# Eight pairs of feed-forward units by seven Strassen products, in a gated cross-attention block

### What is the reference?

```python
x = x + tanh(g_xattn[0]) * xattn(layernorm(x), ctx, Wq, bq, Wk, bk)   # softmax(query key^T) mixes layernorm(x)
def ffn(x, gate_w, up_w, gate_s, up_s, down_w, down_s):               # x: (4, 512, 512), 1408 hidden columns
    g = einsum('th,ih->ti', x, gate_w) * gate_s
    u = einsum('th,ih->ti', x, up_w) * up_s
    return einsum('ti,hi->th', silu(g) * u, down_w) * down_s
x = x + tanh(g_ffn[0]) * ffn(layernorm(x), ...)
```

### Which lines change?

In batches 2 and 3 the units 1 to 8 go through gate and up by pairs. The gate and up weights of a unit are cut into four blocks (two halves of the inputs, gate or up), the rows into four (two halves of the inputs, two halves of the rows), and the eight block products are replaced by Strassen's seven (in Winograd's form, with sums of blocks). Each product is a bank of two halves of 256 columns, one for each unit of the pair. VectorE makes the sums of the products, the four sums of weight blocks for eight units, and the four sums of row blocks for batches 2 and 3, which are split into two pieces and transposed like the rows. The downs of batches 2 and 3 run three units behind the gates. In the attention stage `mix_scale` moves from after `mean_scale` of the next batch to before the first `x1` of its own, and the statistics of batch 1's rows are made in two halves around `turned_lo_half` of the last batch.

```diff
+        def pair_of(n):
+            b, i = n // NU, n % NU
+            if b in PAIRED and 1 <= i <= 2 * PAIRS:
+                return (b - PAIRED[0]) * PAIRS + (i - 1) // 2
+            return None
+
+        def singles_to(n):
+            return sum(pair_of(m) is None for m in range(n + 1))
+
+        def steps():
+            n = 1
+            while n <= LAST:
+                yield n, pair_of(n)
+                n += 1 if pair_of(n) is None else 2
...
+            def product(n, bank, weight, which, blk):
+                for j in range(2):
+                    for k in range(2):
+                        for ap in (HI, LO):
+                            last = MM(sc[:, bank, j * H:(j + 1) * H], weight(n + j, which, k),
+                                      rows16[n // NU][:, ap, blk, :, k, :],
+                                      start=(j == 0 and k == 0 and ap == HI), stop=(j == 1 and k == 1 and ap == LO))
+                return last
+
+            def pair(n, p):
+                b = n // NU
+                pe.wait_ge(rows_in, (b + 1) * TURN)
+                if p > 0:
+                    pe.wait_ge(gate_right_kept, p)
+                product(n, 2, block_weight, 0, B11).then_inc(p1_done, 1)
+                down(n - 3, 0)
+                if p > 0:
+                    pe.wait_ge(up_right_kept, p)
+                product(n, 3, block_weight, 1, B21).then_inc(p2_done, 1)
+                down(n - 3, 1)
+                pe.wait_ge(sums_in, (b - PAIRED[0] + 1) * TURN)
+                pe.wait_ge(w_summed, 2 * SUMS)
+                if pair_of(n - 1) is None:
+                    pe.wait_ge(silu_done, n)
+                    pe.wait_ge(hidden_ready, n)
+                else:
+                    pe.wait_ge(up_left_kept, p)
+                    pe.wait_ge(u5_kept, p)
+                product(n, 0, sum_weight, 1, T2).then_inc(p6_done, 1)
+                down(n - 3, 2)
+                product(n, 1, sum_weight, 0, T1).then_inc(p5_done, 1)
+                down(n - 3, 3)
+                pe.wait_ge(p1_kept, p + 1)
+                product(n, 2, sum_weight, 3, B22).then_inc(p3_done, 1)
+                down(n - 2, 0)
+                pe.wait_ge(gate_left_kept, p + 1)
+                product(n, 3, sum_weight, 2, T3).then_inc(p7_done, 1)
+                down(n - 2, 1)
+                pe.wait_ge(u2_kept, p + 1)
+                product(n, 0, block_weight, 3, T4).then_inc(p4_done, 1)
+                down(n - 2, 2)
+                down(n - 2, 3)
...
+            for n, p in steps():
+                if p is not None:
+                    pair(n, p)
+                    continue
+                gate_up(n)
+                if n < LAG3 - 1 or n > LAG3:
+                    for t in range(T):
+                        down(n - (1 if n < LAG3 else 3), t)
+            last_downs()
...
+            def keep_p1(p):
+                act.wait_ge(p1_done, p + 1)
+                if p > 0:
+                    act.wait_ge(u2_kept, p)
+                A(p1, sc[:, 2, :], ACT.Copy).then_inc(p1_kept, 1)
+
+            def silu_pair(n, p):
+                act.wait_ge(gate_left_kept, p + 1)
+                act.wait_ge(gate_right_kept, p + 1)
+                act.wait_ge(hidden_ready, n)
+                for j in range(2):
+                    A(silu_out[:, (n + j) % 2, :], gate_sum[:, j, :, :].rearrange("p r c -> p (r c)"), ACT.Silu,
+                      scale=usc[:, GATE, (n + j) % NU:(n + j) % NU + 1]).then_inc(silu_done, 1)
...
+            def row_sums(b, which):
+                before = (b - PAIRED[0]) * SUMS
+                dve.wait_ge(normed, (b + 1) * T)
+                dve.wait_ge(sums_lo, 2 * (b - PAIRED[0]))
+                for n in which:
+                    if n == T1:
+                        add, sub = block_of_rows(0, RIGHT), block_of_rows(0, LEFT)
+                    if n == T3:
+                        add, sub = block_of_rows(1, RIGHT), block_of_rows(0, RIGHT)
+                    if n == T2:
+                        dve.wait_ge(t_summed, before + 1)
+                        add, sub = block_of_rows(1, RIGHT), T_sums[:, 0, :, :]
+                    if n == T4:
+                        dve.wait_ge(t_summed, before + 3)
+                        add, sub = block_of_rows(1, LEFT), T_sums[:, 1, :, :]
+                    V.tensor_tensor(T_sums[:, n - T1, :, :], add, sub, ALU.subtract).then_inc(t_summed, 1)
+
+            def row_sums_lo(b, h):
+                dve.wait_ge(sums_hi, 2 * (b - PAIRED[0]) + h + 1)
+                V.scalar_tensor_tensor(out=pieces[:, LO, T1 + 2 * h:T1 + 2 * h + 2, :, :], in0=T_sums[:, 2 * h:2 * h + 2, :, :],
+                                       scalar=ROWS, in1=pieces[:, HI, T1 + 2 * h:T1 + 2 * h + 2, :, :],
+                                       op0=ALU.mult, op1=ALU.subtract).then_inc(sums_lo, 1)
+
+            def weight_sums(g, which):
+                u = slice(1 + g * PAIRS, 1 + (g + 1) * PAIRS)
+                out = slice(g * PAIRS, (g + 1) * PAIRS)
+                gate0, gate1, up0, up1 = (W16[:, u, n * H:(n + 1) * H] for n in range(4))
+                s1_, s2_, s3_, s4_ = (W_sums[:, out, n, :] for n in range(SUMS))
+                before = g * SUMS
+                dve.wait_ge(w_hi, NU)
+                dve.wait_ge(w_checked, NU)
+                for n in which:
+                    if n == 1:
+                        V.tensor_tensor(s1_, up0, up1, ALU.add).then_inc(w_summed, 1)
+                    if n == 3:
+                        V.tensor_tensor(s3_, gate0, up0, ALU.subtract).then_inc(w_summed, 1)
+                    if n == 2:
+                        dve.wait_ge(w_summed, before + 1)
+                        V.tensor_tensor(s2_, s1_, gate0, ALU.subtract).then_inc(w_summed, 1)
+                    if n == 4:
+                        dve.wait_ge(w_summed, before + 3)
+                        V.tensor_tensor(s4_, gate1, s2_, ALU.subtract).then_inc(w_summed, 1)
...
                 inverse_sums(b + 1, 0, 2)
                 row_stats(b + 1, (0,))
                 inverse_sums(b + 1, 2, 2)
+                mix_scale(b)
                 if b == 0:
-                    mix_scale(0)
                     V.tensor_tensor(prod[:, 0, :], scales[:, GATE, :], scales[:, UP, :], ALU.mult).then_inc(prods, 1)
                     dve.wait_ge(prods, 1)
                     V.scalar_tensor_tensor(out=prod[:, 1, :], in0=prod[:, 0, :], scalar=1.0, in1=prod[:, 0, :],
...
                     V.tensor_scalar(bound[:, 0:1], sc[:, 2, 0:1], TINY, None, ALU.max).then_inc(bound_kept, 1)
-                mix_scale(b + 1)
                 x1(b, 3)
...
-            row_stats2(1)
+            row_stats2(1, (0, 1))
+            turned_lo_half(B - 1, 1)
+            row_stats2(1, (2, 3))
             variance2(1)
-            turned_lo_half(B - 1, 1)
+            mix_scale(B - 1)
             shift2(1)
...
+            def by_unit(bank):
+                return sc[:, bank, :].rearrange("p (j c) -> p j c", j=2)
+
+            def gate_left(n, p):
+                dve.wait_ge(p1_kept, p + 1)
+                dve.wait_ge(p2_done, p + 1)
+                dve.wait_ge(silu_done, n)
+                V.tensor_tensor(gate_sum[:, :, LEFT, :], p1.rearrange("p (j c) -> p j c", j=2), by_unit(3),
+                                ALU.add).then_inc(gate_left_kept, 1)
+
+            def u2(p):
+                dve.wait_ge(p6_done, p + 1)
+                V.tensor_tensor(gate_part[:, :, 1, :], p1.rearrange("p (j c) -> p j c", j=2), by_unit(0),
+                                ALU.add).then_inc(u2_kept, 1)
+
+            def u5(p):
+                dve.wait_ge(p5_done, p + 1)
+                dve.wait_ge(u2_kept, p + 1)
+                V.tensor_tensor(gate_part[:, :, 0, :], gate_part[:, :, 1, :], by_unit(1), ALU.add).then_inc(u5_kept, 1)
+
+            def gate_right(p):
+                dve.wait_ge(p3_done, p + 1)
+                dve.wait_ge(u5_kept, p + 1)
+                V.tensor_tensor(gate_sum[:, :, RIGHT, :], gate_part[:, :, 0, :], by_unit(2), ALU.add).then_inc(gate_right_kept, 1)
+
+            def up_right(n, p):
+                dve.wait_ge(p7_done, p + 1)
+                dve.wait_ge(hidden_ready, n)
+                V.tensor_tensor(up_sum[:, :, 1:3, :], gate_part, by_unit(3).unsqueeze(2).to_broadcast([P, 2, 2, H]),
+                                ALU.add).then_inc(up_right_kept, 1)
+
+            def up_left(p):
+                dve.wait_ge(p4_done, p + 1)
+                dve.wait_ge(up_right_kept, p + 1)
+                V.tensor_tensor(up_sum[:, :, LEFT, :], up_sum[:, :, 2, :], by_unit(0), ALU.add).then_inc(up_left_kept, 1)
+
+            def hidden_of_pair(n, j, p):
+                dve.wait_ge(silu_done, n + j + 1)
+                dve.wait_ge(up_left_kept, p + 1)
+                dve.wait_ge(hid_lo, n + j - 1)
+                V.scalar_tensor_tensor(out=hid[:, (n + j) % 2, :], in0=up_sum[:, j, 0:2, :].rearrange("p r c -> p (r c)"),
```

(242 more changed lines are left out.)

162 lines of the change are left out of this document (70 added, 92 removed).

### What does the profiler show before the change?

The page is one execution under the profiler, slowest core; times in us unless marked ns, Lnnn a source line. Parts: engine busy times, 40 slices in busy tenths (PEclk is TensorE's granted clock), DMA queues, the critical chain, the costliest instruction groups (busy, mean ns, idle before and its releaser), DMA issues.

```text
span 315.8 us, 3771 instructions
## 1 busy us (share of the span) xinstructions
PE 306.3 (97%) x1434; PEld 167.6 (53%) x1434; DVE 179.7 (57%) x299; ACT 148.9 (47%) x224; POOL 51.8 (16%) x49
## 2 busy tenths in 40 slices
PE   7999999899999999999999999999999999999992
PEld 6788887777744444444444444444444444444441
DVE  3889999999788747236623431754252253222354
ACT  4797478796467455432246343223643422222430
POOL 1355725162000000006010000601000042000020
PEclk9999999999999999999999999999999999999999
DMA  7914940640554790001201310030151003000003
GB/s 271 424 39 154 426 155 0 171 95 2 199 199 149 189 279 19 0 0 50 85 0 34 73 28 0 0 135 0 32 69 33 0 3 133 0 0 2 0 1 139
DMA packets 21957, 28.35 MB, mean 90 GB/s; under 512 B 17584, under 2 KB 17840, under 8 KB 20528
## 3 DMA queue, kind: packets, MB, share of 16 engines
q1 hardware_dynamic: 21648, 27.54, 27.9%
q10 hardware_dynamic: 288, 0.52, 0.4%
HBM read 19.67 MB, written 4.19 MB: 76 GB/s over the span
## 4 chain that ended last, share of the span: by engine, by line
PE 84%; DVE 11%; DMA 2%; issue 1%; POOL 1%; ACT 0%; SPq 0%; DVEq 0%
PE sc L345 47%; PE slot L350 23%; PE slot L332 7%; DMA craw<-ctxT 2%; DVE st L684 2%; DVE st L651 1%; PE slot L287 1%; DVE X L678 1%; DVE mixT L672 1%; PE slot L309 1%; PE sc L303 1%; PE sc L305 1%; PE sc L304 1%; PE sc L287 1%; DVE nb L666 1%
## 5 line engine op out<-in xcount | busy, mean ns | idle before, releaser
L345 PE MATMUL sc<-rows,W 128*128 128x512 f16 x704 | 158.8, 379 | 0.0
L345 PEld LDWEIGHTS sc<-rows,W 128*128 128x128 f16 x704 | 68.8, 98 | 82.9 <-issue 0.3
L350 PE MATMUL slot<-W,hid 128*128 128x512 f16 x346 | 81.6, 379 | 0.0
L791 DVE SCALAR_TENSOR_TENSOR work<-sc,usc,craw 128x512 f32<-128x512 f32 x44 | 33.0, 750 | 82.7 <-PE sc L345 75.5
L581 ACT ACTIVATE hid<-work 128x512 f16<-128x512 f32 x44 | 27.7, 629 | 79.0 <-DVE work L791 79.0
L350 PEld LDWEIGHTS slot<-W,hid 128*128 128x128 f16 x346 | 33.7, 98 | 40.8 <-DVE hid L796 0.4
L577 ACT ACTIVATE craw<-sc,usc 128x512 f32<-128x512 f32 x44 | 30.0, 683 | 48.1 <-PE sc L345 48.1
L796 DVE TENSOR_TENSOR hid<-work,hid 128x512 f16<-128x512 f32 x44 | 33.5, 761 | 29.9 <-ACT hid L581 29.9
L332 PE MATMUL slot<-mixT,xs 128*128 128x512 f32 x192 | 45.4, 393 | 0.2 <-DVE mixT L672 0.2
L959 POOL TENSOR_TENSOR xraw<-X,xraw 128x512 f32<-128x512 f32 x13 | 16.1, 1266 | 147.1 <-DVE xraw L836 147.0
L332 PEld LDWEIGHTS slot<-mixT,xs 128*128 128x128 f32 x192 | 35.6, 188 | 8.0 <-DVE mixT L672 0.9
(11 more groups left out here) (84 smaller groups left out, 194.3 us busy)
## 6 DMA issues: line engine op xcount, KB each, us to landing
wraw<-wu SPq DMA_DIRECT2D x11, 768.0 KB, 4.5
xraw<-xT SPq DMA_DIRECT2D x4, 1024.0 KB, 5.5
X<-x SPq DMA_DIRECT2D x4, 1024.0 KB, 10.2
out<-xraw SPq DMA_DIRECT2D x3, 1024.0 KB, 3.9
craw<-ctxT SPq DMA_DIRECT2D x3, 512.0 KB, 6.1
out<-xraw SPq DMA_DIRECT2D x3, 256.0 KB, 2.7
craw<-ctxT ACTq DMA_DIRECT2D x2, 256.0 KB, 4.2
work<-wqk SPq DMA_DIRECT2D x1, 256.0 KB, 3.6
```

The costliest lines, as they stand in the source:

```text
L345: last = MM(sc[:, m, :], gate_up_weight(i % NU, m, k), rows16[:, buf, ap, :, k, :], start=(k == 0 and ap == HI), stop=(k == T - 1 and ap = ...
L350: return MM(slot[:, t, :], hid16[:, hp, i % T, t * P:(t + 1) * P], down_weight(i), start=(i == 0 and hp == HI), stop=(i == stop and hp == LO))
L791: V.scalar_tensor_tensor(out=hid[:, n % 2, :], in0=sc[:, UP, :], scalar=usc[:, UP, u % NU:u % NU + 1], in1=silu_out[:, n % 2, :], op0=ALU. ...
```

### What were the times without the change?

| what | value |
|---|---|
| time, median of 3 runs | 318.64 us (317.74 to 318.68) |
| the profiled execution's own time | 317.91 us |
| its span in the profile | 315.8 us |
| TensorE busy | 306.3 us, 97% of the span |
| VectorE busy | 179.7 us, 57% |
| ScalarE busy | 148.9 us, 47% |
| GpSimd busy | 51.8 us, 16% |
| granted clock of TensorE | 0.999 |

### Faster or slower?

The kernel now needs 1.4% less time.

The changed kernel takes 313.78 us (median of 4 runs, 313.29 to 314.09) against 318.42 us for the kernel before beside it. The ratio is 0.9863, with a 95% interval of 0.9847 to 0.9879: 4.6 us faster, by the interval 3.9 to 4.9. The span went from 315.8 to 311.6 us.

What follows compares the result with a forecast made beforehand. The prediction took TensorE to bound the kernel where the change acts, the last two batches. 318.64 us less 6.3 for the pairs, less 1.0 for the attention orders, plus 0.5 for stalls gave 311.8 us, range 309.5 to 315.5.

Steps and rivals of the forecast that it cites:

- 0.8 us a pair, 6.3 us for eight: Gate and up of batches 2 and 3: seven products take 6.05 to 6.25 us instead of 6.9; eight pairs save 6.3.
- 0.5 us for stalls in the pairs: Pairs of batches 2 and 3: TensorE waiting on VectorE's sums adds 0.5 us, given lagged downs and four returning banks.
- 37 of 38 us in four pairs: Batch 2: sums, hidden products, low parts and batch 3's preparation fill VectorE to about 37 of 38 us.
- more than a microsecond to spare: Pairs: downs three units behind and four banks returning in turn leave each VectorE sum more than a microsecond.
- 1.0 us for the two orders in attention: Attention stage: the two orders can remove TensorE's waits on VectorE, 0.9 us on the turn for one; 1.0 us counted.
- the wait that they take away: Attention stage: TensorE's wait on VectorE at the turn, 0.9 us, which the two orders can take away.
- The strongest way to the other side: Pairs: half of 4.6 us of sums exposed, each losing 2.3 and gaining 0.8, about 330 us; chance of slower 0.09.

### Why was the prediction right, and where it was off?

The kernel went from 318.42 to 313.78 us, ratio 0.9863 (0.9847 to 0.9879). The prediction was 311.8 us within 309.5 to 315.5: the direction and the range held, the point was 2.0 us too low.

**The main cause: TensorE streams fewer columns, at full pace.** TensorE set the time of the last two batches, and a pair has seven products of 8 matmuls of 256 columns in place of the columns of eight. The prediction gave back 0.8 us a pair, 6.3 us for eight. Measured: a matmul of 256 columns followed the last one after 0.109 us, against 0.216 us for 512, and a pair took 9.57 us against 10.36, 8 x 0.79 = 6.3 us. With one product of each pair made twice, so that the columns were again those of before, the kernel took 318.81 us against 317.43 us for the kernel before beside it (1.0043, 1.0026 to 1.0060). So the gain is the columns: with them back, nothing of it is left.

**The step that failed: 0.5 us for stalls in the pairs.** They cost 1.97 us: 0.87 and 0.72 in the second pair of batches 2 and 3, and 0.19 at each of the two handovers from the last pair to a single unit, which waits for the pair's last sum on VectorE (it ended about 0.15 us before TensorE's next start). The prediction counted VectorE at 37 of 38 us in four pairs and took each sum to have more than a microsecond to spare. VectorE's total in batch 2 was about right (36.1 us of 39.3), the spread was not: VectorE also scales the four finished row tiles in a batch's first pair, and right behind that GpSimd adds these tiles to the residual. Two low pieces of VectorE, whose inputs both lie in SBUF, ran beside two of these adds and took 3.06 us in place of about 1.35; the next pair's first sum came late, and TensorE waited for it. With these adds held back until that sum had been made, and VectorE's order left as it was, the low pieces took 1.28 us, the two waits were gone (the handovers kept their 0.19) and the kernel took 312.08 us (0.9814, 0.9798 to 0.9830). By the ratios that is 1.6 us less than the changed kernel's 0.9863, as the two waits had cost (0.87 + 0.72).

In the contested stretch the times look as if the two engines took turns: the first low piece, begun at 209.03 us, ended at 210.42 us, after an add had ended at 209.87; the second, begun at 210.35 us, ended at 212.10 us, after the next add had ended at 211.55. In the run with the adds held back, VectorE's sums with one input in PSUM kept 0.67 to 0.69 us beside them. The Trainium skill, SBUF — State Buffer, "Who interferes with whom", says that a VectorE instruction with two SBUF inputs contends with a GpSimd instruction that reads SBUF, and that one with at most one SBUF input, outside the two-port modes, doesn't. By these numbers the traces agree.

**The other step that failed: 1.0 us for the two orders in attention.** TensorE did end attention 1.6 us earlier (83.39 against 84.95 us for the next unit's start). But the first down began at 88.73 us, before at 88.46: it waited 1.71 us for a low piece that stood in VectorE's queue behind the check of unit 2's weights. That check waits for ScalarE, which takes the signs of these weights, and ScalarE for the load, which came no earlier (the signs began at 84.13 us, before at 83.86). In both kernels the first down began 4.60 us after the signs, and so it did in the two kernels with only the orders or only the pairs. In the kernel before TensorE came to it, 3.45 us after the unit's start at 84.95, just as the piece was ready; there was nothing to gain ahead of it. With the orders put back and the pairs left the kernel took 313.72 us (0.9865); with the orders alone, without pairs, 318.40 against 318.23 us (1.0006, 0.9994 to 1.0018). They are worth nothing here that these runs can tell. The prediction read the wait that they take away without asking what the units after attention wait for.

Whether a better order of the queues would free them is settled in part. With the signs and the check of unit 2's weights moved behind the two pieces that the first down reads, the first down waited no more, but TensorE waited at unit 2 and the kernel took 313.26 us (0.9847); with unit 3's moved as well it waited 1.3 us at unit 3, and the kernel took 312.81 us (0.9855). Neither is told apart from the changed kernel's 0.9863, though by the first one's trace some 0.7 us came through. Each time ScalarE's SiLU stood behind a wait for the next load. In the run with GpSimd's adds held back, the chain of waits passes through this load (start, us, what):

```profile
75.17 1.20 DVE st L835 x2
...
78.17 0.10 DVE wraw L902
...
79.85 0.09 DVE wraw L902
...
79.96 4.37 DMA wraw<-wu
...
84.35 1.49 ACT W L604
...
85.87 1.77 DVE wraw L902 x2
87.63 0.67 DVE X L829
88.30 0.61 DVE hid L995
...
88.95 1.90 PE slot L461 x8
```

The load (`wraw<-wu`) starts when VectorE has checked unit 0's weights (L902), whose buffer, one of two, it overwrites, and that check stands in VectorE's queue behind the statistics of batch 1 (L835). Whether an earlier check or a third buffer would let the orders pay wasn't tried.

**The strongest way to the other side**, TensorE waiting at every bank for half of the sums, 330 us, didn't come: with four banks and a lag of three units TensorE had no wait in the first and third pair of either batch.

The account: 6.3 us from the pairs, less 1.97 in their stalls, less 0.27 at the first down, is 4.1 us; the span fell by 4.2 and the time by 4.6 (3.9 to 4.9). Against the prediction the stalls cost 1.5 us more and the orders brought 1.3 us less, 2.7 together; that the point missed by only 2.0 is in part luck, as the time fell by 0.5 more than the account and the kernel before took 0.2 less beside it.

### What carries over to other kernels?

Where TensorE streams without a gap, fewer columns pay in full here, even as matmuls half as long (0.109 against 0.216 us); but the engine that makes the sums becomes nearly full, and its mean share (36 of 39 us) says less than the one stretch where the last work on the old batch (scaling and adding its finished rows) and the new pair's sums meet. Look there for a second engine on the same memory: 1.6 us came back by moving two adds of GpSimd a batch away from two operations of VectorE with both inputs in SBUF, with no work removed. And before counting a wait that an earlier stage loses, ask what the next stage waits for: 1.6 us of attention ended in a wait behind a load that came no earlier.

### What was not expected of the hardware?

Two VectorE operations of 512 columns with both inputs in SBUF took 3.06 us beside two GpSimd adds, and 1.28 us without them; the adds took 2.95 us against 2.50. VectorE's operations with one input in PSUM didn't lengthen beside the same adds (1.21 us for 1024 columns beside an add, 1.22 without one). The kernel before has the same collision once a batch, and no wait of TensorE hung on it: one low piece took 1.69 us in place of 0.69 beside the last of four adds (143.39 to 148.34 us), and the same came at the end of the two batches after.
